# Self-attention: ScalarE instead of VectorE writes the high part of the second LayerNorm's transposed result

## What was changed

In self-attention the high part of XT is written by ScalarE, in step i for pair i-6 after xh of pair i+3 and before the Exp of pair i+1. VectorE's instruction for it is taken out; VectorE waits for ScalarE's semaphore a_x1h at the place where it stood, and then writes the two low parts as before.

```diff
-            v_x1h = sem("v_x1h")
+            a_x1h = sem("a_x1h")
...
                             nc.scalar.activation(xh[:, 1 - u, 0, :], psT[:, 1, P:2 * P], ACT.Copy, scale=S).then_inc(a_xh, 1)
+                        if has(i - 6):
+                            n = i - 6
+                            act.wait_ge(p_x1t, n + 1)
+                            nc.scalar.activation(XT[:, 0, 2 * n:2 * n + 2, :], psT[:, 1, 0:P].rearrange("p (b t) -> p b t", t=T),
+                                                 ACT.Copy, scale=S).then_inc(a_x1h, 1)
                         if has(i + 1):
                             act.wait_ge(v_sub, i + 2)
...
                         if has(i - 7):
-                            n = i - 7
-                            dve.wait_ge(p_x1t, n + 1)
-                            if has(i + 2):
-                                dve.wait_ge(a_xh, i + 3)
-                            nc.vector.tensor_scalar(XT[:, 0, 2 * n:2 * n + 2, :], psT[:, 1, 0:P].rearrange("p (b t) -> p b t", t=T),
-                                                    S, None, ALU.mult).then_inc(v_x1h, 1)
+                            dve.wait_ge(a_x1h, i - 6)
                         if has(i + 2):
                             n = i + 2
                             dve.wait_ge(a_xh, n + 1)
...
                         if has(i - 7):
                             n = i - 7
-                            dve.wait_ge(v_x1h, n + 1)
```

## The program it belongs to

```python
def _layernorm(x, axis=-1, eps=1e-05):
    m = jnp.mean(x, axis=axis, keepdims=True)
    v = jnp.var(x, axis=axis, keepdims=True)
    return (x - m) / jnp.sqrt(v + eps)

x = x + attn(_layernorm(x), Wq, Wk, Wv)          # 16 query heads of 8, one key and value head
x = x + xattn(_layernorm(x), ctx, ...)           # two LSTM layers and attention over ctx, 64 steps
x = x + ffn(_layernorm(x), router_W, W1, W2, ...) # 8 experts, the best one per token
# attn:
q = (x @ Wq.T).reshape(B, S, NH, DK).transpose(0, 2, 1, 3)
k = x @ Wk.T
v = x @ Wv.T
dist = jnp.einsum('bhqd,bkd->bhqk', q, k) * scale
dist = jax.nn.softmax(dist, axis=-1)
att = jnp.einsum('bhqk,bkd->bhqd', dist, v)
```

## Where the time went without the edit

| What | Value |
|---|---|
| time, median of 3 (lowest, highest) | 1565.74 us (1564.3, 1566.23) |
| profiled execution, its own time | 1570.4 us |
| its span | 1568.7 us |
| busy in the span: PE, PEld, DVE, ACT, POOL | 85%, 76%, 69%, 47%, 38% |
| mean granted TensorE clock | 0.965 |
| Exp of self-attention (ACT, L671), 64 times | first starts at 97.1 us, last at 398.8 us |
| high part of XT (DVE, L727), 59 of them between 160 and 520 us | 276 ns each; the next DVE instruction starts 0.19 us after it (334.92, 335.11) |
| ACT's idle time in one step, before prT (L649) | 0.81 us, ended by PE's transposes |
| a step's hq, hk, pv on ACT start at | 337.73, 338.32, 338.64 us |

### Its profile

One profiled execution on the slowest core, in us unless ns is written; L12 is line 12 of the kernel. 1 busy time (PEld: TensorE's weight loads), 2 busy tenths in 40 slices (PEclk: granted clock), 3 DMA queues, 4 the chain that ended last, 5 costly groups with the idle time before them and its releaser, 6 DMA issues. The chain is left out here.

```text
span 1568.7 us, 83724 instructions
## 1 busy us (share of the span) xinstructions
PE 1335.8 (85%) x34523; PEld 1195.8 (76%) x34523; DVE 1089.8 (69%) x4580; ACT 742.8 (47%) x2203; POOL 599.5 (38%) x1485
## 2 busy tenths in 40 slices
PE   0867888888499999999999999999999999839997
PEld 0556666666388888888888888888888888729996
DVE  7778999999456666666666666666666666636664
ACT  0656777787234444444444444444444444315553
POOL 1337555555402333333333333333333333224444
PEclk9979999999699999999999999999999999959999
DMA  8000000000320000000000000000000000022332
GB/s 255 1 2 16 17 17 17 17 17 17 110 53 11 19 16 18 19 16 18 19 16 18 19 16 18 19 16 18 19 16 18 19 16 18 14 82 80 95 96 56
DMA packets 49055, 52.62 MB, mean 34 GB/s; under 512 B 6026, under 2 KB 42252, under 8 KB 48168
## 3 DMA queue, kind: packets, MB, share of 16 engines
q1 hardware_dynamic: 41040, 32.50, 7.4%
q0 software_dynamic: 5344, 12.66, 2.3%
q10 hardware_dynamic: 2296, 2.14, 0.4%
HBM read 28.31 MB, written 19.42 MB: 30 GB/s over the span
## 5 line engine op out<-in xcount | busy, mean ns | idle before, releaser
L1076 PE MATMUL sc_ab<-h_a,KH 128*128 128x48 f16 (+2 forms) x4096 | 123.2, 183 | 2.2 <-DVE h_a L1413 2.2
L1076 PE MATMUL sc_ab<-h_b,KH 128*128 128x48 f16 (+2 forms) x4096 | 123.4, 183 | 0.3 <-issue 0.2
L1149 ACT ACTIVATE gt_a<-z_a,sc 128x256 f32<-128x256 f32 x128 | 60.6, 474 | 128.9 <-PE z_a L1003 128.9
L1126 PEld LDWEIGHTS mx_ab<-pmv_b,VH 128*128 128x128 f16 x4096 | 107.1, 96 | 16.3 <-DVE pmv_b L1456 16.3
L1126 PE MATMUL mx_ab<-pmv_b,VH 128*128 128x16 f16 x4096 | 113.0, 169 | 5.3 <-DVE pmv_b L1456 0.4
L1003 PE MATMUL z_a<-h_a,WL 128*128 128x64 f16 x2304 | 112.4, 193 | 5.6 <-DVE h_a L1405 2.0
L1003 PE MATMUL z_b<-h_b,WL 128*128 128x64 f16 x2304 | 112.0, 193 | 5.6 <-DVE h_b L1405 0.4
L1076 PEld LDWEIGHTS sc_ab<-h_a,KH 128*128 128x128 f16 x4096 | 113.1, 96 | 2.3 <-DVE h_a L1413 2.3
L1076 PEld LDWEIGHTS sc_ab<-h_b,KH 128*128 128x128 f16 x4096 | 113.3, 96 | 0.7 <-issue 0.5
L1126 PE MATMUL mx_ab<-pmv_a,VH 128*128 128x16 f16 x4096 | 112.2, 169 | 0.4 <-DVE pmv_a L1456 0.2
L1149 ACT ACTIVATE gt_b<-z_b,sc 128x256 f32<-128x256 f32 x128 | 60.6, 473 | 107.0 <-PE z_b L1003 107.0
(11 more groups left out here) (295 smaller groups left out, 3847.9 us busy)
## 6 DMA issues: line engine op xcount, KB each, us to landing
xr<-sorted_x SPq DMA_DIRECT2D x71, 129.0 KB
X<-in_x SPq DMA_DIRECT2D x8, 512.0 KB, 8.2
XT<-in_ctxT SPq DMA_DIRECT2D x4, 1024.0 KB
x_scratch<-X SPq DMA_DIRECT2D x8, 512.0 KB, 3.2
x1r<-x_scratch SPq DMA_DIRECT2D x64, 64.0 KB, 1.9
X<-in_w SPq DMA_DIRECT2D x1, 2048.0 KB, 9.0
sorted_x<-zt SPq DMA_DIRECT2D x12, 129.0 KB, 3.7
out<-ys,xr POOLq DMA_INDIRECT x71
```

The costliest lines, as they stand in the source:

```text
L1076: mm = nc.tensor.matmul(A.S[:, WIDE * n:WIDE * n + streamed(n)], KH[:, k, pair * P:(pair + 1) * P], A.h[1][:, 2 * n:2 * n + streamed(n) // ...
L1126: mm = nc.tensor.matmul(A.M[:, WIDE * n:WIDE * (n + 1)], VH[:, k, pair, :], A.pm[:, 2 * n:2 * n + WIDE // 2, :].rearrange("p b k -> p (b k)"),
L1149: nc.scalar.activation(L.gt[l][:, :, :].rearrange("p g b -> p (g b)"), L.z[l][:, 0:4 * GB], ACT.Tanh, scale=sc[:, I0 + l:I0 + l + 1]).then ...
```

## Forecast, written ahead of the run

The prediction took a ScalarE-TensorE circle without slack to bound the 4.64 us steady step. 52 steps times 0.19 us, about 10 us, on 1565.7 gave 1575.5 us, likely 1571 to 1579; slower by over 0.2%: 88%.

## On the chip

Run time went up by 0.54%.

| | before | after |
|---|---|---|
| time, median (lowest, highest), 5 runs each | 1565.74 us (1564.3, 1566.98) | 1575.8 us (1572.37, 1577.28) |
| ratio of times, 95% interval | | 1.0054 (1.0038 to 1.007) |
| profiled execution: its own time, span | 1570.4, 1568.7 us | 1575.8, 1573.8 us |

The kernel became slower by 10.1 us in the medians; the interval of the ratio makes that 6 to 11 us. The two profiled executions differ by only 5.1 us in span, because the one of before took 1570.4 us, more than any of its five timed runs. So the stage is compared by itself, not by the span.

What follows compares the result with a forecast made beforehand.

Steps and rivals of the forecast that it cites:

- The circle: Self-attention steady step, 4.64 us: Exp, pr transposes, query/key products, hq, hk, pv, xh, Exp follow without slack; additions delay every step.
- The price of a copy: ScalarE's added 128x128 copy between xh and Exp: estimated 0.19 us a step, near the 0.18 us from xh to Exp.
- How many steps pay: Copy precedes Exp in 57 of 64 steps; 52 counted as paying, since first ones over 5 us may hide it.
- The end of the stage: Last pairs, where the stage drains: one more handover each, a few tenths of a us added in all.
- The sum: Whole kernel: 52 steps times 0.19 us, about 10 us, on 1565.7 us, giving 1575.5 us.
- VectorE's relief: VectorE loses an instruction worth about 0.19 us; only some 0.05 us usable before its max waits for pv's transposes.
- The other side: VectorE sets the pace, copy hides in ScalarE's 0.8 us idle: 57 steps save 0.05 us, near 1563 us; faster by over 0.2%: 5%.

## Afterwards

### Why the prediction was right

The main cause of the measured outcome: the added ScalarE copy stands between xh and Exp, inside a closed circle of ScalarE and TensorE that has no slack: Exp, TensorE's transposes of pr, its products and its transposes of the next inputs, xh, and Exp again. It lengthens each steady step from 4.64 to 4.81 us. The same kind of copy put at that place in the kernel before, with VectorE's work untouched, gave 4.83 us a step and 1578.3 us in all; put behind Exp it gave 4.64 us a step and 1568.1 us, not told apart from before (ratio 1.0009, 0.9995 to 1.0022).

- *The circle.* The prediction said that Exp, the transposes of pr, the query and key products, hq, hk, pv, xh and the next Exp follow each other without a gap, so that whatever is added there comes back in every step. That the circle is closed and takes the copy in full held: in the changed kernel all other distances stay within 0.02 us, and only the one from xh to Exp grows, from 0.18 to 0.33 us. Its course was misread in one part. hq, hk, pv and xh are not issued back to back; xh starts 0.09 us after the end of TensorE's transpose of x1n and waits for it, and ScalarE alone would have been there some 0.17 us sooner (an estimate). The circle stays on TensorE until xh. For this change it makes no difference, since the copy stands behind xh, which both courses share; for a copy between hq and pv the prediction's circle would have given the full cost, and no run here shows that.
- *The price of a copy.* It was estimated at 0.19 us, somewhat more than the distance from xh to Exp. It measured 0.17 us a step, a tenth less. The copy lasts 0.27 us, but Exp starts 0.16 us after it.
- *How many steps pay.* Of the 57 steps with a copy 52 were taken as paying, because the first ones, with GpSimd splitting weights, might hide it. The trace has 49 steady steps that gave 8.05 us together; one of them hid the copy, since it had taken 4.79 us before. The six steps with a copy ahead of them gave 0.4 us: one, which had been at 4.64 us already, paid in full, one got shorter by 0.11 us, and two of over 7 us took 0.16 and 0.17 us more. What those two owe to the copy is not shown, since the first of them also took 0.14 us more in the kernel where GpSimd filled the high part and ScalarE had no copy (7.22, 7.36 us).
- *The end of the stage.* A few tenths were expected for handovers between ScalarE and VectorE. They did not come: at the very end one pair took 1.25 us before and 1.23 us after. Instead the end got 1.1 us shorter in the profiled execution, where the granted clock behind the last Exp was 1.00 instead of 0.72; the transposes there took 1.97 us before and 1.10 us after. This term had the wrong sign. The edit need not be the reason: with a copy put behind Exp in the kernel before, and a step of 4.64 us, the clock there was 1.00 as well.
- *The sum.* About 10 us, 1575.5 in all, against 10.1 us and 1575.8 measured. That the two agree to 0.3 us is luck: the stage shows 8.8 us from the first Exp to the last and 7.7 us at the start of the recurrence. The interval of the timed ratio, 6 to 11 us, holds these. Where the rest of 10.1 us lies is not shown. The stages behind, with the same instructions, took between 1134.6 and 1140.9 us in the five profiled executions, and 1140.5 us in that of before, which was 4.7 us above its kernel's median; scatter of this size is enough for the rest.
- *VectorE's relief.* It was said that at most 0.05 us of the 0.19 us could be used, since the max over the scores waits for TensorE's transposes of pv. With the high part filled by GpSimd, and neither VectorE nor ScalarE writing it, the step stayed at 4.64 us and the time at 1565.75 us (ratio 0.9996, 0.998 to 1.0011). VectorE then waited 0.17 us before the max. So the gain was nothing that can be measured. The 0.05 us were too many as well: in both kernels the max starts 0.10 us after the end of those transposes, so before the change it already started as soon as it could.
- *The other side.* The strongest way to a faster kernel was that VectorE, nearly without idle time, set the pace, with ScalarE's copy vanishing in its 0.8 us of idle time. The copy does vanish there, as far as the steady steps show, but only where that idle time is, behind Exp and before prT. Ahead of Exp it can't use it.

The Trainium skill, "Perfetto Trace Analysis", section "Identifying the Most-Contended Engine", advises to find the engine with the highest occupancy and optimize that first. By its 99% in the steady steps (217.8 of 220 us) that would be VectorE, and here the measurement says otherwise: 8 us less work on it in 220 us bought nothing. Its section "Optimization Strategy" says to look for the gaps on the chosen engine and what ends them. In this trace VectorE had next to no gap to close; TensorE had two a step, 0.46 us ended by VectorE's KS and, behind the scores and the transposes of pv, 0.31 us ended by Exp; the later one lies on the circle.

### What to carry to other kernels

In a software pipeline, find the circle that closes on itself: go back from one instance of an instruction to the next, always to what released it, until it closes, and cost a moved instruction by whether it lands inside that circle. Where two engines run side by side in it, as ScalarE and TensorE do here between the products and xh, only the one that comes last belongs to it: compare the start that waits with the ends of both. Idle time of an engine helps only at the place where it lies: 0.8 us of it before prT were worth nothing to a copy placed ahead of Exp, and took a like copy behind Exp with the steady step unchanged. An engine that is 99% busy may still not set the pace; a kernel that leaves one of its instructions out shows this.

### What was not expected of the hardware

- VectorE, 99% busy, was itself held by the circle of 4.64 us. The small instructions ahead of the max start some 0.08 us before the shown end of the one before them (334.72, 334.92, 335.11, 335.30, each 0.28 us long), the max only 0.02 us before it (335.56), so an estimated 0.06 us of waiting was hidden there, too little to be reported as idle time; freed of 0.19 us of work, it reported 0.17 us.
- A 128x128 copy on ScalarE took 0.30 us with the next instruction 0.20 us after it when it read SBUF, and 0.27 us with 0.16 us when it read PSUM. The Trainium skill, "VectorE: DVE Perf Modes", section on the TRN2 errata, has a fixed cost of 224 cycles for SBUF and 172 for PSUM on ScalarE at 1.2 GHz; with 128 elements that is an estimate of 0.29 and 0.25 us. The order and, within 0.01 us, the SBUF figure agree with the trace; the PSUM figure is 0.02 us low.
- The granted TensorE clock differed between executions around the same work, behind the last Exp (0.72 before, 1.00 after) and in the early steps (0.88 before, 0.80 with the copy behind Exp). The stretches where it differed came out 1 to 2 us apart, which is up to a fifth of what was measured here, so the clock has to be read before small differences are put down to an edit.
